# Two causal attention stages of a four-sequence transformer: the mask leaves the score products, and GpSimd clears the transposed probabilities

## The diff under test

In the differential and splat stages the four mask products of each diagonal block are no longer issued, and the first product of a bank now starts its accumulation. The exponentials are taken of unmasked scores. After them GpSimd sets the entries of future keys in each diagonal block of `pT` to zero, with one `affine_select` of 128 x 512 elements for each of a unit's four key tiles (`clear_future`), and TensorE waits for that (`cleared`) ahead of the tile's value products. The value products and all that follows them come one slot later. GpSimd's other work is cut into parts that lie in different slots. The rope stage keeps its mask products.

```diff
--- before.py
+++ after.py
@@ -1496,7 +1496,8 @@
     span = LANES * maps
     lanes = units * LANES
     E_LAG = span + 6
-    V_LAG = LANES + E_LAG + 1
+    selected = kind != "rope"
+    V_LAG = LANES + E_LAG + (2 if selected else 1)
     V_GAP = 1
     ROWS_LAG = V_LAG + V_GAP + 2
     OUT_LAG = ROWS_LAG + {"rope": 2, "splat": 3, "differential": 16}[kind]
@@ -1505,8 +1506,8 @@
         return b * per_batch * LANES
 
     MOMENTS, NORMED, FIRST_T, PROJECT = {"rope": (-44, -42, -38, -34), "differential": (-60, -57, -52, -48),
-                                         "splat": (-92, -89, -84, -80)}[kind]
-    ARGUED, BENT = -64, -40
+                                         "splat": (-90, -87, -82, -78)}[kind]
+    ARGUED, BENT = -62, -40
     SUMMED_LAG = 4
     strips = ("q", "k", "k2") if kind == "differential" else ("q", "k")
     topped = "m" if kind == "splat" else "q"
@@ -1568,6 +1569,7 @@
     max_ready = c.counter("strip_max_ready", lanes)
     e_filled = c.counter("strip_e_filled", lanes)
     exp_done = c.counter("strip_exp_done", lanes)
+    cleared = c.counter("strip_cleared", NT * units)
     group_done = c.counter("strip_group_done", groups)
     combined = c.counter("strip_combined", groups)
     split_ready = c.counter("strip_split_ready", groups)
...
@@ -1811,7 +1822,7 @@
                 rows = slice(STRIP * j, STRIP * (j + 1))
                 s = b * NG + g
                 bank = c.bank[:, E_BANKS[lane % len(E_BANKS)], :]
-                for i, at in KEY_LANES[lane_kind]:
+                for i, at in () if selected else KEY_LANES[lane_kind]:
                     for part in range(NT):
                         first = at + part * STRIP
                         nc.tensor.matmul(bank[:, first:first + STRIP], future[rows, part, :], eye[rows, :],
@@ -1820,13 +1831,14 @@
                 if kind == "splat":
                     for i, at in KEY_LANES[lane_kind]:
                         nc.tensor.matmul(bank[:, at:at + T - i * P], minus[rows, m, :], queries[rows, i * P:T],
-                                         start=False, stop=False, skip_group_check=True)
+                                         start=(at == 0), stop=False, skip_group_check=True)
                     queries = strip["q"][:, s % 3, :]
                 keys = strip["k2" if m and kind == "differential" else "k"][:, s % 3, :]
                 rows = strip_rows(j, m)
                 for i, at in KEY_LANES[lane_kind]:
                     last = nc.tensor.matmul(bank[:, at:at + T - i * P], keys[rows, i * P:(i + 1) * P],
-                                            queries[rows, i * P:T], start=False, stop=True, skip_group_check=True)
+                                            queries[rows, i * P:T], start=(kind == "differential" and at == 0), stop=True,
+                                            skip_group_check=True)
                 last.then_inc(e_filled.sem, 1)
 
             def values(bank, b, part, tiles):
@@ -1834,6 +1846,8 @@
                 u = b * per_batch + part
                 g = part // maps
                 for i in tiles:
+                    if selected:
+                        after(pe, cleared, NT * u + i + 1)
                     for j in range(HG):
                         last = nc.tensor.matmul(bank[STRIP * j:STRIP * (j + 1), i * P:T],
                                                 v_rows[:, b % 2, i, (g * HG + j) // kv_repeat, :],
@@ -1860,7 +1874,8 @@
                     n = number[("values", *divmod(u, per_batch))]
                     assert plan[n - 2][0] < slot
                     wait_drained(pe, *plan[n - 2][1:])
-                    after(pe, exp_done, LANES * (u + 1))
+                    if not selected:
+                        after(pe, exp_done, LANES * (u + 1))
                     values(m_bank(n), *divmod(u, per_batch), range(1))
                 for f in due(slot):
                     fill(*f)
@@ -2172,7 +2187,7 @@
                 last = nc.gpsimd.tensor_tensor(out, out, second[:, :, :, :], ALU.add)
                 last.then_inc(combined.sem, 1)
 
-            def scale_outputs(s):
+            def square_outputs(s):
 
                 b, g = divmod(s, NG)
                 out = attn[:, b % 2, :, g * HG * DH1:(g + 1) * HG * DH1].rearrange("p t (h d) -> p t h d", d=DH1)
@@ -2180,11 +2195,23 @@
                 after(pool, combined, s + 1)
                 nc.gpsimd.tensor_tensor(by_tile(square), out, out, ALU.mult).then_inc(square_ready.sem, 1)
                 link(nc.gpsimd.tensor_tensor(out, out, by_tile(gain), ALU.mult))
+
+            def scale_outputs(s):
+
+                b, g = divmod(s, NG)
+                out = attn[:, b % 2, :, g * HG * DH1:(g + 1) * HG * DH1].rearrange("p t (h d) -> p t h d", d=DH1)
                 after(pool, sums_of_squares, s + 1)
                 link(nc.gpsimd.tensor_scalar(mean_sq[:, :], mean_sq[:, :], 1.0 / DH1, RMS_EPS, ALU.mult, ALU.add))
                 link(nc.gpsimd.tensor_tensor(rms[:, :], mean_sq[:, :], halves[:, :], ALU.pow))
                 scale = rms[:, :].rearrange("p (t h a) -> p t h a", t=NT, a=1).broadcast_to([P, NT, HG, DH1])
                 nc.gpsimd.tensor_tensor(out, out, scale, ALU.mult).then_inc(group_done.sem, 1)
+
+            def clear_future(u, tile, lanes_done):
+
+                after(pool, exp_done, u * LANES + lanes_done)
+                block = pT[:, u % 2, :, KEY_AT[tile]:KEY_AT[tile] + P]
+                nc.gpsimd.affine_select(out=block, in_=block, compare_op=ALU.is_ge, fill=0.0, base=0,
+                                        pattern=[[0, HG], [1, P]], channel_multiplier=-1).then_inc(cleared.sem, 1)
 
             nc.gpsimd.memset(mask[:, :], 0.0).then_inc(mask_filled.sem, 1)
             if kind == "differential":
@@ -2209,21 +2236,35 @@
                 for b in range(B):
                     if slot == batch_slot(b) + MOMENTS:
                         norm.pool(pool, b)
-                    if kind == "splat" and b and slot == batch_slot(b) + ARGUED:
-                        arguments(pool, nc.gpsimd, link, b)
-                    if kind == "splat" and b and slot == batch_slot(b) + BENT + 1:
-                        make_features(pool, nc.gpsimd, link, b)
+                    for part in range(4):
+                        if kind == "splat" and b and slot == batch_slot(b) + ARGUED + 2 * part:
+                            arguments(pool, nc.gpsimd, link, b, part)
+                        if kind == "splat" and b and slot == batch_slot(b) + BENT + 1 + 2 * part:
+                            make_features(pool, nc.gpsimd, link, b, part)
+                u, at = divmod(slot - E_LAG, LANES)
+                if selected and 0 <= u < units and at == 4:
+                    clear_future(u, 0, 4)
+                if selected and 0 <= u < units and at == 8:
+                    clear_future(u, 1, 8)
+                if selected and 0 < u <= units and at == 0:
+                    clear_future(u - 1, 2, LANES)
+                    clear_future(u - 1, 3, LANES)
                 s, at = divmod(slot - ROWS_LAG - LANES, span)
                 if two and at == 0 and 0 <= s < groups:
                     combine(s)
                     if kind == "differential":
-                        scale_outputs(s)
+                        square_outputs(s)
+                s, at = divmod(slot - ROWS_LAG - SUMMED_LAG - 2 - LANES, span)
+                if kind == "differential" and at == 0 and 0 <= s < groups:
+                    scale_outputs(s)
     norm.end(B)
     chain.finish()
     pool_chain.finish()
     for s in (*loaded.values(), zeroed, mask_filled, mask_ready, eye_ready, future_loaded, m_filled, *m_drained.values(), s_filled, max_ready,
               e_filled, exp_done):
         s.end(1)
+    if selected:
+        cleared.end(1)
     if two:
         for s in (combined, sums_ready, setup_exp):
             s.end(1)
```

More of the change, by code:

```diff
@@ L1645, in group_of, with arguments, make_features @@
             return u // per_batch, u % per_batch // maps, u % maps
-        def arguments(eng, ops, link, b):
+        def arguments(eng, ops, link, b, part=None):
             per_splat = lambda a: a.rearrange("p (a n) -> p a n", a=1).broadcast_to([P, 2 * NT, H1 * 8])
             by_tile = lambda a: a[:, :, :, :, :].rearrange("p s t h n -> p (s t) (h n)")
[L1651 to L1657, removed]
+            if part in (None, 0):
+                wait_drained(eng, "kf", b, 1)
+                link(ops.tensor_tensor(by_tile(gauss), by_tile(gauss), per_splat(half_p2[:, :]), ALU.subtract))
+            if part in (None, 1):
+                link(ops.tensor_tensor(by_tile(tilt), by_tile(tilt), per_splat(p_dir[:, :]), ALU.subtract))
+            if part in (None, 2):
+                ops.tensor_tensor(by_tile(gauss), by_tile(gauss), per_splat(held["logs"][:, 0, :]), ALU.mult)
+            if part in (None, 3):
+                ops.tensor_tensor(by_tile(tilt), by_tile(tilt), per_splat(inv_norm[:, :]), ALU.mult).then_inc(args_ready.sem, 1)
```

(14 more changed lines are left out.)

## What the kernel has to compute

```python
# second attention of layer 0 ("differential"): 16 heads, two score maps each, 8 wide
scores = jnp.einsum('bhtd,bhsd->bhts', q, k)
causal = jnp.triu(jnp.full((T, T), -jnp.inf, jnp.float32), k=1)
scores = jnp.nan_to_num(scores + causal)
probs = jax.nn.softmax(scores.astype(jnp.float32), axis=-1).astype(scores.dtype)
probs = probs.reshape(B, H, 2, T, T)
aw = probs[:, :, 0] - lam * probs[:, :, 1]
attn = jnp.einsum('bhts,bhsd->bhtd', aw, v)
rms = jax.lax.rsqrt(jnp.mean(attn * attn, axis=-1, keepdims=True) + EPS)
attn = attn * rms * g_subln
...
# first attention of layer 1 ("splat"): 16 heads, two score maps each, 16 wide
scores = jnp.einsum('bhid,bhjd->bhij', q, k) / jnp.sqrt(jnp.float32(hd))
std_out = out_proj(jax.nn.softmax(jnp.where(mask, scores, neg), axis=-1))
...
gsa_scores = scores + position_sensitivity * splat_attn
gsa_out = out_proj(jax.nn.softmax(jnp.where(mask, gsa_scores, neg), axis=-1))
return (1.0 - blend) * std_out + blend * gsa_out
```

## The kernel as it stood

| quantity | value |
|---|---|
| time, median of 3 runs | 3861.7 us (3861.38 to 3867.76) |
| profiled execution, time | 3865.12 us |
| profiled execution, span | 3863.4 us |
| TensorE busy | 3546.8 us (92%) |
| TensorE weight loads | 2152.1 us (56%) |
| VectorE busy | 1805.0 us (47%) |
| ScalarE busy | 1094.6 us (28%) |
| GpSimd busy | 270.1 us (7%) |
| mask products, differential stage | from 1060.1 us to 1550.8 us of the span |
| mask products, splat stage | from 1777.0 us to 2304.6 us of the span |

### Its profile

How to read it: one execution, slowest core, us unless ns; L and a number is a source line. 1 busy time by engine, 2 the same in 40 slices (tenths; PEclk the granted TensorE clock), 3 DMA queues, 4 the chain that set the end, 5 groups by cost and what they waited for, 6 DMA issues and landing times. The chain is left out here.

```text
span 3863.4 us, 59724 instructions
## 1 busy us (share of the span) xinstructions
PE 3546.8 (92%) x23540; PEld 2152.1 (56%) x23540; DVE 1805.0 (47%) x5895; ACT 1094.6 (28%) x2238; POOL 270.1 (7%) x323
## 2 busy tenths in 40 slices
PE   8989899995799999559999998999997998899998
PEld 5656566663466665336666555444444665544444
DVE  4544445445365564446556434333335554333333
ACT  2323233331054454014454442000001444200000
POOL 0000000001011121101101000000000000000000
PEclk9999999997699998569999778999998998999999
DMA  2111111110000000010000001112210001012121
GB/s 68 44 41 44 38 48 43 43 43 8 13 2 2 2 2 2 6 42 1 2 2 2 1 2 57 30 32 44 32 14 13 2 2 53 9 30 45 31 32 31
DMA packets 35522, 92.30 MB, mean 24 GB/s; under 512 B 7012, under 2 KB 12260, under 8 KB 32744
## 3 DMA queue, kind: packets, MB, share of 16 engines
q1 hardware_dynamic: 32232, 80.82, 8.8%
q0 software_dynamic: 3072, 8.39, 0.7%
HBM read 69.93 MB, written 2.10 MB: 19 GB/s over the span
## 5 line engine op out<-in xcount | busy, mean ns | idle before, releaser
L2103 DVE CUSTOM_DVE_ANT_0 splat_added<-bank,splat_mask 128x384 f32<-128x384 f32 (+3 forms) x512 | 230.7, 488 | 203.0 <-PE bank L1799 201.5
L2103 DVE CUSTOM_DVE_ANT_0 differential_added<-bank,differential_mask 128x384 f32<-128x384 f32 (+3 forms) x512 | 231.7, 488 | 154.9 <-PE bank L1799 148.3
L1799 PE MATMUL bank<-splat_k_strip,splat_q_strip 32*128 32x128 f32 (+7 forms) x1024 | 279.5, 499 | 6.3 <-DVE splat_tops L2103 5.7
L1799 PE MATMUL bank<-differential_k_strip,differential_q_strip 32*128 32x512 f32 (+3 forms) x1024 | 263.7, 495 | 12.8 <-DVE differential_q_rows L2103 12.0
L1828 PE MATMUL bank<-differential_top_strip,differential_k_strip 32*128 32x512 f32 (+3 forms) x1024 | 271.6, 490 | 0.0
L1828 PE MATMUL bank<-splat_q_strip,splat_k_strip 16*128 16x512 f32 (+7 forms) x1024 | 271.1, 468 | 0.0
L696 DVE COPY big_pT<-bank 128x128 f32<-128x128 f32 (+3 forms) x256 | 125.7, 491 | 290.1 <-PE bank L546 289.0
L523 PE MATMUL bank<-x_normed_T,big_w 128*128 128x512 f32 x512 | 251.8, 617 | 0.0
L1901 ACT ACTIVATE splat_pT<-bank 128x512 f32<-128x512 f32 (+1 forms) x384 | 188.7, 524 | 212.5 <-PE bank L1828 209.8
L2594 ACT ACTIVATE moe_silu<-bank 128x512 f32<-128x512 f32 x64 | 38.2, 597 | 738.9 <-PE bank L2489 738.9
L1901 ACT ACTIVATE differential_pT<-bank 128x512 f32<-128x512 f32 (+1 forms) x384 | 185.6, 525 | 190.3 <-PE bank L1828 189.3
(11 more groups left out here) (377 smaller groups left out, 6861.8 us busy)
## 6 DMA issues: line engine op xcount, KB each, us to landing
big_w<-in_big_w SPq DMA_DIRECT2D x64, 449.0 KB, 3.2
moe_w<-in_moe_w SPq DMA_DIRECT2D x16, 1248.0 KB, 5.6
moe_rep<-moe_softT SPq DMA_DIRECT2D x128, 128.0 KB
big_wo<-in_big_wo POOLq DMA_DIRECT2D x64, 128.0 KB, 2.3
moe_sw<-in_moe_shared SPq DMA_DIRECT2D x2, 1088.0 KB, 5.4
x_resid<-in_x SPq DMA_DIRECT2D x1, 2048.0 KB, 8.3
out<-x_resid SPq DMA_DIRECT2D x1, 2048.0 KB, 7.5
splat_pT<-in_splat_pos SPq DMA_DIRECT2D x1, 1024.0 KB, 7.1
```

What stands on the lines that cost most here:

```text
L1799: last = nc.tensor.matmul(bank[:, at:at + (i + 1) * P], queries[rows, i * P:(i + 1) * P], keys[rows, 0:(i + 1) * P], start=True, stop=True)
L2103: last = nc.vector.tensor_tensor_reduce(scratch, bank[:, at:at + width], mask[:, T - width:T], 1.0, -3e38, ALU.add, ALU.max, top)
```

## Forecast, written ahead of the run

TensorE was taken to bound both stages. Removing 1024 sets at 0.11 us gives 113 us, three quarters counted, about 85; with a few microseconds for stalls and one slot per stage, net about -85 us: 3776 us, range 3735 to 3830.

## Measured

The kernel now needs 0.75% more time.

The change makes the kernel slower: 3896.4 us (median of 6 runs, 3875.07 to 3912.06) against 3865.2 us (median of 6, 3861.38 to 3868.47). The ratio is 1.0075, with a 95% interval of 1.0042 to 1.0107. The profiled execution has a span of 3909.5 us, 46.1 us more than before; it took 3911.1 us and is the second longest of the six, so what is read from its trace shows rather more of the loss than the medians do.

The account below looks back on a forecast made before the run.

Parts of the forecast that it names:

- TensorE bounds the stages, since it is busy 60 of 60 us: Dense stretch of the differential stage: TensorE busy 60.00 of 60 us, VectorE 37.73, ScalarE 34.92; other engines wait for TensorE.
- A set of four mask products costs 0.11 us of the path: Both stages: each of 1024 sets delays TensorE's list 0.11 us; 113 us if all count, about 85 us expected.
- The later slots cost one slot per stage: Both stages: one slot each, plus a few microseconds for stalls on the last two tiles' clears.
- The joins between sequences lose part of the gain: Some of the 113 us is lost at joins or where TensorE meets its own strips; three quarters counted.
- GpSimd has room for the clears: 256 clears, at most 1.2 us each and 4.7 us per unit of near 12.8 us; GpSimd busy 14.62 of 60 us.
- The strongest way to the other side is a lower clock, ending near 3896 us: Both stages: thinner products or clear stalls lower the clock to 0.74 for a further third, adding 119 us; slower: chance 0.08.

## Review

### Why the prediction was wrong

The prediction was 3776 us, 85 us faster; the kernel became 31 us slower.

**The main cause of the outcome is TensorE's clock in the splat stage.** Its mean granted clock fell from 0.92 to 0.80, and the stage went from 527.0 to 591.8 us in the profiled executions. With the change in the differential stage alone, the kernel took 3846.8 us, 20 us less than before, and the splat stage kept its clock (0.93): the whole loss, 50 us by the medians (3846.8 to 3896.4 us), comes from the splat stage. Cut into its groups of two units (a unit is one score map of four heads), the stage has five groups that ran at full clock in both kernels, together 9.7 us longer after, and ten in which the changed kernel fell below full clock, together 61.1 us longer. So most of the loss lies where the clock fell, and a small part where both ran at full clock.

**Which part of the change lowers the clock: each half by itself.** With the mask products gone and the old slots kept in that stage, the clock was 0.73 and the kernel took 3912.1 us. With the mask products kept and the later slots alone (value products one slot later, the next sequence's preparation two), it was 0.85 and 3945.2 us. GpSimd's clears are not what lowers it: the changed kernel without them, and so without masking in that stage, stood at 0.82 and took 3907.3 us. Two things were not run: the products gone in the old slots with no clears either (TensorE's weight loads waited 1.5 us for the clears in that stage), and the two shifts of slots apart. Nor are the mask products something that holds the clock wherever they stand: put back into the changed kernel they left it at 0.80, and doubled in the kernel before they left it at 0.89.

**Where it falls.** At the end of each group VectorE splits the row maxima into three bf16 pieces. Of the changed kernel's ten falls in the splat stage nine come 3 to 7 us behind the start of that split, of the four before three. At the first of them TensorE had just waited 0.38 us for VectorE, and was in the score products of 16 rows with which the next group begins. With that split on GpSimd the kernel before held a clock of 0.98 and took 3827.3 us, so VectorE's hold on TensorE there seems to be one trigger; the changed kernel with the same edit still stood at 0.87 and took 3885.6 us, so it is not the only one. The Trainium skill ("TensorE: Matmul & The Clock Gate", section "What's actually happening") says that "the default state is throttled, and activity releases the throttle", with 1.2 and 2.4 GHz as the two states. The traces agree as to these two levels, 0.50 and 1.00 of full speed. What stays open is which property of the thinner or shifted stream of products the gate answers to: the profile shows TensorE busy 98% of the stage (584.68 of 594 us) at 0.80.

**Step by step:**

- *TensorE bounds the stages, since it is busy 60 of 60 us.* This step failed. TensorE was recorded busy, but where the lanes are wide its pace after was VectorE's: the row maxima follow one another without a gap, 0.61 us apart, and TensorE waits for the score bank that each one frees. The Trainium skill ("Trainium Kernel Development and Optimization", section "Performance Expectations") warns that matmul busy time is a bad measure of how close a kernel is to its limit, because matmuls are pipelined; the trace agrees, with TensorE recorded busy for 79.97 of 80 us in a stretch of the differential stage after the change, in which its weight loads waited 13.3 us for VectorE.
- *A set of four mask products costs 0.11 us of the path, so 1024 sets are worth up to 113 us and three quarters of that in fact.* This term was mis-sized. It counts 2.7 us for the 32 sets of a group. With the later slots held fixed, a group of the splat stage at full clock took 28.1 us with the products and 27.2 without, and one at a join between sequences 51.3 and 49.0: 0.03 to 0.07 us a set, against the 0.083 counted. The distance between two starts was measured rightly, but nothing was asked about what would end the wait behind it.
- *The later slots cost one slot per stage.* This term was mis-sized too, and took the gain back. Without the rest of the change they brought an ordinary group of the splat stage, at full clock, from 27.1 to 28.1 us, and one at a join from 45.2 to 51.3 us. So with both parts of the change a unit took 13.45 us against 13.43 before. In the differential stage two units took 25.3 us before and 25.8 us after; there the two parts were not tried apart. Over 80 us of its dense part the sets were 10.9 us at 0.11 us each, and TensorE's wait for VectorE grew by 9.8 us.
- *The joins between sequences lose part of the gain.* The other way round: they are where the differential stage gained. Two joins fell from 55.2 and 54.6 us to 43.9 and 45.6 us, as GpSimd's group scaling, cut in two, no longer stands ahead of the next sequence's normalisation and a wait of 9.0 us went. This is read from the two traces; cutting the scaling alone was not tried. In the splat stage the joins cost more after, by 3.8 us in each of two.
- *GpSimd has room for the clears.* Right: 0.64 us each against the bound of 1.2 us, and in the splat stage groups at full clock took 27.1 and 26.9 us without them, as with them.
- *The strongest way to the other side is a lower clock, ending near 3896 us.* The mechanism was named and it decided the outcome, at 3896.4 us. Its chance, at most the 0.08 for slower, was put far too low, though the trace of before had the clock at 0.74 in the last 165 us of the splat stage, with TensorE busy 164.02 us of them. That row showed a stage whose clock already fell with hardly a gap to explain it. The size agreeing is chance: the sum behind it took the saved 85 us as given and spread the lower clock over both stages, while the differential stage kept its clock (0.93 and 0.94).

### What to carry to other kernels

A product that TensorE issues is worth its time only if no other engine's release ends the next wait: follow the wait through the bank that the list needs next, and price the removal by the unit's period at full clock. Price what comes along with it, here a later slot, in a run of its own: two parts that cancel look like a part that does nothing. Where a trace shows the granted clock falling in a stage whose TensorE looks busy throughout, treat any change to the stream there, thinner or merely shifted by a slot, as a risk of its own, and count the falls and what precedes them ahead of the products. Here the better lever was at the spot that precedes the falls: the five small operations of VectorE's split, moved to GpSimd, took 40 us off the kernel as it was, partly through the clock (0.98 against 0.92) and partly because a group at full clock became 0.8 us shorter.

### What the runs showed that was not expected

- The clock fell to one half with hardly a gap in TensorE's record: 0.38 us ahead of the fall at 1843 us, in a stage with TensorE busy 584.68 of 594 us.
- Later slots alone, with the same products (value products one slot later, the next sequence's preparation two), cost 78 us in a stage of 527 us.
- The two halves of the change do not add. Against the kernel before, the later slots alone cost 78 us in the splat stage; the rest of the change, with the old slots in that stage, left the kernel 45 us slower, although its differential stage had gained about 20 us; both together left it 31 us slower.
